# A two-layer graph network on one core: the third part of the node terms moves from VectorE to GpSimd

### Which function is being tuned?

```python
h = jnp.maximum(_layernorm(x, axis=-1), 0.0)
x = x + L0(h, W0, b0, W1, b1, W2, b2, src, dst)      # two rounds of the lines below
    # h_self = x @ W1[i] + b1[i]
    # h_nb   = x @ W0[i] + b0[i]
    # agg    = segment_sum(h_nb[edge_src], edge_dst)
    # x      = concatenate([h_self, agg]) @ W2[i] + b2[i]
    # x      = x / std(x, ddof=1)
h = jnp.maximum(_layernorm(x, axis=-1), 0.0)
x = x + L1(h, edge_index, edge_attr_32, ...)         # gated messages, segment_sum, update, layer norm
```

### What does the change do?

The function `low_of`, which makes the third part of a batch, is taken out of VectorE's program and its loop over steps, and put into GpSimd's, between the loop that issues the 50 gathers and the waits for them. The arithmetic and the semaphores are the same.

```diff
@@ block.gpsimd @@
                             pool.indirect_dma_start(found[:, c, :].bitcast(I32), None, tile_rows,
                                                     bass.IndirectOffsetOnAxis(tile_i[:, c:c + 1], axis=0))\
                                 .then_inc(found_in[h], 16)
+                    def low_of(b):
+                        pool.wait_ge(mid_done, b + 1)
+                        for rows, first, last in pieces(b):
+                            i = pool.tensor_tensor(terms(rows, b, first, last, 2),
+                                                  spread(left[0:rows, b % 2, first:last, :]),
+                                                  terms(rows, b, first, last, 1), ALU.subtract)
+                        i.then_inc(low_done, 1)
+
+                    for b in range(batches):
+                        low_of(b)
                     for h in range(JC // JB):
                         pool.wait_ge(found_in[h], 16 * JB)
@@ block.vector @@
-                    def low_of(b):
-                        dve.wait_ge(mid_done, b + 1)
-                        for rows, first, last in pieces(b):
-                            i = dve.tensor_tensor(terms(rows, b, first, last, 2),
-                                                  spread(left[0:rows, b % 2, first:last, :]),
-                                                  terms(rows, b, first, last, 1), ALU.subtract)
-                        i.then_inc(low_done, 1)
@@ block.vector, the loop over steps @@
                     for g in range(last_step):
-                        if 0 <= g - 8 < batches:
-                            low_of(g - 8)
                         if g < GROUPS:
                             statistics(g)
                         if 0 <= g - 6 < batches:
```

### What did one profiled run look like?

The page is one execution under the profiler, slowest core; times in us unless marked ns, Lnnn a source line. Parts: engine busy times, 40 slices in busy tenths (PEclk is TensorE's granted clock), DMA queues, the critical chain, the costliest instruction groups (busy, mean ns, idle before and its releaser), DMA issues.

```text
span 6792.8 us, 137160 instructions
## 1 busy us (share of the span) xinstructions
PE 6268.4 (92%) x36789; PEld 5440.4 (80%) x36790; DVE 3673.3 (54%) x14393; ACT 2510.6 (37%) x4891; POOL 4830.0 (71%) x4908
## 2 busy tenths in 40 slices
PE   4899999999899999799999999999999999999998
PEld 3788888888677777588888888888888888888887
DVE  7788888886223323355555555555555555555554
ACT  4677777776111111123332332333233233323223
POOL 3577777773677777477777777777777777777776
PEclk7899999999999999855555555555555555555555
DMA  6566666666888888533333333333333333333332
GB/s 202 192 226 219 218 222 227 223 218 209 297 305 304 293 294 308 187 94 94 94 94 95 94 95 94 94 94 94 95 94 94 94 94 94 94 95 94 94 94 78
DMA packets 503197, 1068.87 MB, mean 157 GB/s; under 512 B 271118, under 2 KB 363379, under 8 KB 464451
## 3 DMA queue, kind: packets, MB, share of 16 engines
q1 hardware_dynamic: 222526, 597.39, 24.0%
q0 software_dynamic: 207184, 436.93, 23.5%
q10 hardware_dynamic: 73074, 29.50, 1.6%
HBM read 764.45 MB, written 302.13 MB: 157 GB/s over the span
## 4 chain that ended last, share of the span: by engine, by line
POOL 43%; issue 14%; POOLq 0%; DMA 0%; PE 0%; DVE 0%; DVEq 0%; ACT 0%; SPq 0%; ACTq 0%
POOL g_got L2094 43%; POOLq L2090 0%; POOLq L183 0%; DMA g_idx<-idx_dram 0%; PE g_seg L2197 0%; DMA g_got<-rows_p,g_idx 0%; DMA g_x_row<-x_mid 0%; DMA out<-g_row 0%; DVEq L2103 0%; ACT L2221 0%; POOLq L2066 0%; DVE g_sums L2106 0%; SPq L193 0%; DVE g_row L2280 0%; PE g_node L2169 0%
## 5 line engine op out<-in xcount | busy, mean ns | idle before, releaser
L2094 POOL DMA_INDIRECT g_got<-rows_p,g_idx x3125 | 2957.6, 946 | 1021.0 <-issue 1021.0
L2187 PE MATMUL g_edge<-w_edge,g_attr 32*128 32x192 f32 (+2 forms) x7500 | 2360.1, 500 | 31.1 <-DMA g_attr<-in_edge_t 31.1
L2187 PEld LDWEIGHTS g_edge<-w_edge,g_attr 32*128 32x128 f32 x7500 | 2044.9, 327 | 98.5 <-issue 74.9
L2197 PEld LDWEIGHTS g_seg<-g_hot,g_msg 128*97 128x97 f32 x6250 | 1067.2, 280 | 570.4 <-DVE g_sums L2106 343.3
L2287 DVE TENSOR_TENSOR g_got<-g_got,g_edge 128x960 f32<-128x960 f32 x625 | 721.5, 1154 | 1434.3 <-DMA g_got<-rows_p,g_idx 1427.8
L2197 PE MATMUL g_seg<-g_hot,g_msg 128*97 128x32 f32 x6250 | 1143.0, 350 | 263.8 <-DVE g_sums L2106 253.8
L2232 ACT ACTIVATE g_got<-g_got 128x480 f32<-128x480 f32 x625 | 376.5, 602 | 2723.2 <-DVE g_got L2287 2723.2
L1093 POOL DMA_INDIRECT a_z_got<-g_rows,a_z_src x816 | 943.0, 1156 | 268.2 <-issue 230.8
L1049 ACT ACTIVATE blk<-a_build 128x784 bf16<-128x784 f32 x1184 | 966.1, 823 | 420.4 <-PE a_build L1044 418.7
L1444 PE MATMUL a_y<-g,blk 128*128 128x288 bf16 x7252 | 1065.1, 285 | 0.2 <-ACT blk L1049 0.2
L1093 POOL DMA_INDIRECT b_z_got<-g_rows,b_z_src x816 | 772.8, 947 | 402.5 <-issue 214.9
(11 more groups left out here) (297 smaller groups left out, 4351.2 us busy)
## 6 DMA issues: line engine op xcount, KB each, us to landing
blocks_a<-blk SPq DMA_DIRECT2D x148, 1568.0 KB
blk<-blocks_a SPq DMA_DIRECT2D x148, 1568.0 KB
g_got<-rows_p,g_idx POOLq DMA_INDIRECT x3125
g_attr<-in_edge_t SPq DMA_DIRECT2D x625, 80.0 KB, 2.1
g_rows<-g SPq DMA_DIRECT2D x48, 288.0 KB
a_z_got<-g_rows,a_z_src POOLq DMA_INDIRECT x816
b_z_got<-g_rows,b_z_src POOLq DMA_INDIRECT x816, 5.0
rows_p<-b_pre_row ACTq DMA_DIRECT2D x73, 96.0 KB
```

Of the source, the lines that this page charges most:

```text
L2094: pool.indirect_dma_start(got[:, k, t * pitch:t * pitch + width], None, table, bass.IndirectOffsetOnAxis(idx[:, at:at + 1], axis=0))\
L2187: i = pe.matmul(p_edge[:, RING3[k], a:b], edge[:, k, t * P:(t + 1) * P], w_edge[:, a - first:b - first], start=True, stop=True)
L2197: i = pe.matmul(p_seg[:, 0:WIN], msg[:, k, t, :], hot[:, k, t, :], start=t == 0, stop=t == TPC - 1)
```

### How fast was the old version?

| | |
|---|---|
| median of three runs | 6811.24 us (6798.77 to 6814.64) |
| the profiled execution | 6794.83 us, span 6792.8 us |
| VectorE busy, 0 to 200 us, by stretches of 40 us | 18.05, 32.39, 31.79, 30.34, 23.47 us |
| ScalarE busy, the same | 6.41, 19.97, 22.23, 21.79, 29.74 us |
| GpSimd busy, the same | 2.09, 16.82, 31.54, 6.68, 0.00 us |
| DMA traffic, the same | 155, 150, 257, 252, 181 GB/s |

### What did the forecast say?

VectorE's in-order stream, with some waits for loads of x, was taken to bound the first stage from 70 to 170 us, ScalarE towards its end. Sum: +47 - 7 - 6 = +34 us, so 6845 us, range 6829 to 6861 us.

### What happened to the run time?

Change in run time: +0.67%.

| | before | after |
|---|---|---|
| median | 6812.17 us (6798.77 to 6814.64, 4 runs) | 6854.88 us (6850.85 to 6858.72, 4 runs) |
| span of the profiled execution | 6792.8 us | 6849.1 us |
| first gather of the next stage begins at | 207.87 us | 250.34 us |

The kernel became slower: ratio 1.0067, 95% interval 1.0049 to 1.0084. The medians differ by 42.7 us, and the next stage begins 42.5 us later. (The two profiled spans differ by 56.3 us; the last 11 us of that arise behind the last of the next stage's 38 gathers of `a_record`, which starts 45.3 us later, in stages that the change does not touch. The medians don't show them.)

The account below looks back on a forecast made before the run.

Parts of the forecast that it names:

- what comes back: First stage, VectorE: relief set against the stop, 7 us from removed subtractions and 6 us from waits for x.
- a stop of 47 us: First stage: VectorE's remainder of batch 2 waits for batch 0's third part, now made behind GpSimd's 50 gathers; 47 us.
- 52 less 6: VectorE stands still from 77 to 129 us, 52 us; faster gathers while it is quiet save about 6 us.
- some 6 us sooner: GpSimd's gathers after 77 us, at 0.94 us each while VectorE is quiet, would save about 6 us.
- Only the buffer was named as the way in: Batch 2's remainder reuses the buffer and waits for the late third part; VectorE's later work stands behind it; 52 us.
- 6 us from waits for x: VectorE's later waits for x, 5.67 and 6.10 us, come in traffic no longer overlapping with gathers; 6 us come back.
- 7 us from the subtractions taken off VectorE: Of 24 removed subtractions some 14 stand where VectorE is the limit, at about 0.48 us each; 7 us.
- GpSimd's subtractions, put at nothing: GpSimd's own subtractions, one per step of 4 us or more, stay hidden even at 2 us each.
- The bound named for the other side: Strongest way to end not slower: VectorE's 18 us idle after 77 us vanishes, stall only 44 us; +19 us, 6830 us.

### Why was the prediction right on the stop and wrong on what comes back?

**The main cause: a stop of 45.35 us.** GpSimd runs its program in order, and the change puts the first third part behind 50 gathers of about 1.25 us each. VectorE's remainder of batch 2 reuses the buffer that this part reads, so it moved from 77.17 to 123.11 us, 45.9 us, and all later work of VectorE with it. The forecast was a stop of 47 us (its own terms, 52 less 6, give 46). Two runs show that the order is the cause and not the engine: with third parts on GpSimd but placed between the gathers the kernel took 6805.03 us beside 6800.7 us of the kernel before, and with third parts on VectorE but made to wait for the last gather it took 6840.44 us. With the change itself it was 6854.88 beside 6812.17 us.

**The gathers got faster in the stop, as forecast.** The forecast let them end some 6 us sooner while VectorE is quiet. They took 0.97 us on average, for 1.10 us before, and the last started at 121.11 us and not 127.39.

**Only the buffer was named as the way in; there is a second.** With ten buffers in place of two, so that no remainder waited behind the gathers, VectorE still stopped, for 32.18 us at the load of x for group 12, because the queue that loads x issues a store of terms first, and that store waits for the same third part. The stage then ended at 236.84 us. With those stores moved behind it ended at 211.94 us and the kernel took 6800.96 us. In the changed kernel that store is reached at 138.95 us, 16 us after its third part was made, so the sum was not hurt by the omission.

**The failed step is what comes back: 13 us were counted, 3.5 us came.** The stop moved batch 2 by 45.9 us and the end of the stage by 42.5 us. Two terms made up the 13 us, and a third was put at nothing: GpSimd's own subtractions were to stay hidden even at 2 us each.

- *6 us from waits for x.* VectorE's waits for x behind that point were 14.3 us before (5.67 + 6.10 + 0.54 + 0.91 + 1.05) and 13.2 us after (0.22 + 2.57 + 6.12 + 0.53 + 3.06 + 0.74). The wait of 5.67 us shrank to 2.57, but that of 6.10 stayed 6.12 (the profile names no releaser for it; it stands before the same statistics), and the wait for group 23 grew from 0.91 to 3.06. The absence of gathers did not thin the traffic: around the first two waits it was 334 GB/s from 110 to 133 us before and 335 from 150 to 173 us after. In both kernels two copies of 1562.5 KB each stand a little ahead of the load of group 15 in SyncE's queue, and that load took 8.13 us to issue before and 6.13 us after; that they set the wait of 6.1 us is likely, and no run tests it.
- *7 us from the subtractions taken off VectorE.* Some of it came, and went again. Up to batch 13 the delay against before shrank from 45.9 to 38.7 us, by 7.3 us, and the 11 subtractions taken out up to there are 5.2 us at some 0.47 us each. But the two terms are not independent: with VectorE keeping its subtractions and only made to wait for the last gather, its later waits for x were 10.4 us and not 13.2, and up to batch 13 the delay shrank by 5.0 us (46.4 to 41.4). So the removal made 2.3 us of difference there and not 5.2, mostly because a VectorE that comes sooner waits longer for the same loads.
- *GpSimd's subtractions, put at nothing.* From batch 13 on the delay grew from 38.7 to 42.5 us. Late in the stage, where ScalarE sets the pace, steps of 4.03 us became 4.57 us wherever `n_shift`, a small instruction of VectorE that ScalarE waits for, was held (five of its last seven took longer, and three steps in which nothing else ended the wait show the 4.57 us). Four steps so lengthened add some 2.2 us, and the longer wait for group 23 another 1.7 us. This is that instruction before, and then after with its neighbours:

```profile
181.99 0.17 DVE L515 SCALAR_TENSOR_TENSOR n_shift<-n_mv,n_std 100x5 f32<-100x5 f32 x1
```

```profile
212.91 0.56 DVE L533 TENSOR_TENSOR left<-t_t,g 128x384 f32<-128x384 f32 x1 [1.28 <-ACT own L785]
213.37 0.91 POOL L488 TENSOR_TENSOR g<-left,g 128x384 bf16<-128x384 f32 x1 [3.66 <-ACT g L792]
213.60 0.70 DVE L525 SCALAR_TENSOR_TENSOR n_shift<-n_mv,n_std 100x5 f32<-100x5 f32 x1
214.34 1.90 ACT L766 ACTIVATE n_row<-n_xin,n_shift,n_std 100x96 f32<-100x96 f32 x5 [0.85 <-DVE n_shift L525]
```

`n_shift` takes 0.17 us alone. Begun while GpSimd's subtraction runs it takes 0.70 us and ends at 214.30 us, when the subtraction ends (213.37 + 0.91 = 214.28), and ScalarE starts `n_row` that much later. In the run in which VectorE kept the subtractions, 22 of these averaged 0.166 us and the late steps were 4.04 us. The page "SBUF — State Buffer" of the Trainium skill, section "Who interferes with whom", says that a VectorE instruction with two SBUF inputs contends with a GpSimd instruction that reads SBUF, and that the order of issue decides who blocks. `n_shift` has two such inputs, and this trace agrees, with 0.70 us for 0.17. A row of another run goes further: with ten buffers and the first stores moved behind, `n_shift` began at 130.67 us, before the last seven of GpSimd's nine subtractions in a row, and was still held until the last of them ended (6.64 us), so there the order of issue alone did not decide.

Without the long stop the move still gained nothing: with third parts between the gathers the stage ended at 212.69 us, and with the two waits removed at 211.94 us, both 4 to 5 us later than the 207.87 us before. In both the late steps are 4.57 us. The relief itself is real: with the two waits removed batch 9 came 4.2 us sooner than before, until the 6.64 us of the held `n_shift` took it away.

**The size and the chances.** The forecast of +34 us and 6845 us had the right mechanism and 13 us of relief where 3.5 us were found; the measured 6854.88 us lies in the range of 6829 to 6861 us, since the stop is by far the largest term and was off by less than 2 us. The bound named for the other side, that all 18 us of VectorE's idle time after 77 us might vanish, was far off: it kept 13 us of waits for x alone. The 18 us are also a short count: VectorE's idle times before the change reach 18 us by 173 us, and 31 us by the remainder of batch 23 at 196.82 us.

### What carries over to other kernels?

Before work moves to an engine that seems idle, read what stands ahead of it in that engine's queue, and when its first result is due; here a part due at 70 us was queued behind 50 gathers that ended at 122 us. List every consumer of that result, a store ahead of loads in an in-order transfer queue as much as a reused buffer, for with more buffers the store stopped VectorE for 32.18 us in the buffer's place. And count what the moved instruction does to its neighbours: small VectorE instructions that another engine waits for were held here to the end of GpSimd's, for 0.70 us beside one subtraction and 6.64 us beside a burst.

### What was not expected of the hardware?

- A VectorE instruction on 5 elements per partition was held by a GpSimd subtraction: 0.70 us for 0.17 us. `z_first`, a TENSOR_SCALAR on 24 elements, took 0.22 us before and 0.84 us beside a GpSimd subtraction (201.18 to 202.02 us, the subtraction to 201.99 us).
- A burst holds longer than one instruction. In the run with ten buffers and the first stores moved behind, GpSimd made nine subtractions in a row, from 129.46 to 137.29 us; `n_shift`, begun at 130.67 us, took 6.64 us, and ScalarE stood for 6.92 us before it could go on.
- It holds the other way too. One GpSimd subtraction of 0.91 us took 2.53 us, begun inside VectorE's 3.40 us subtraction of two arrays:

```profile
182.37 3.40 DVE L637 TENSOR_TENSOR dst_rel<-dst_rel,starts 128x3125 f32<-128x3125 int32 x1
184.02 2.53 POOL L488 TENSOR_TENSOR g<-left,g 128x384 bf16<-128x384 f32 x1 [4.32 <-ACT g L792]
```

- TensorE's granted clock read 0.50, the lower of the two levels (1.2 GHz), from 80 to 160 us, while TensorE had no instruction in the first 40 of these; before it read 0.59 and 0.54 in the same two stretches. ScalarE's waits for TensorE's node terms (`t_t`) added up to 3.8 us after and 3.5 us before, so little time was lost by it.
